# An eight-stage transformer tower on one core: a product unit moved from POOL to DVE, a skewed store cut in two, constants prepared earlier

## The chip, the cores and the metric

One core of a Trainium2 chip. The time is that of the whole kernel on the device, in microseconds (us); less is better.

## What is computed

The input x is 64 x 64 x 125 (sequences, channels, tokens). Five residual parts follow one another: a convolutional tokenizer, full attention, an expert-choice mixture of experts, attention over a fixed list of offsets, and a top-1 mixture of experts. The fourth part is the one that the change is mostly about. Cut to what matters:

```python
OFFSETS = [0, 1, ..., 32, 48, 64, 96, 128, ...]     # those of 125 and more never apply here
j = pos[None, :] - deltas[:, None]                   # key position = query position - offset
valid = j >= 0
km = k[:, :, jc] * (1.0 + scale_embed)[None, None, :, None, :]
scores = einsum('bhnd,bhond->bhon', q, km) / sqrt(HD) + eff_pb      # one score per offset o
attn = softmax(where(valid, scores, -inf), axis=2)                  # over the 36 offsets
out = einsum('bhon,bhond->bhnd', attn, v[:, :, jc]) * if_gain
h = h + (out * sigmoid(x @ W_gate + b_gate)) @ W_out + b_out
```

The last part gives each token to one expert: `h = relu(xf @ W1[e] + b1[e]) @ W2[e] + b2[e]`, times the router's score.

## The kernel before

`STAGES` lists eight stages, each a block of five programs, one for each engine: PE (matmul), DVE (vector), ACT (scalar), POOL (GpSimd) and SP (which only issues DMAs). All engines meet between two stages. They are, with their starts in the profiled execution: tokenizer (0 us), attention (86.4), router logits (384.4), choose (439.4), expert choice (597.4), offset attention (818.6), dispatch (1278.1) and top1 (1401.1). Within a stage all order is by semaphores, and each engine runs its own list in order. A stage's semaphores are cleared by SP at the start of the next stage (`clear_old`, L89 to L91), ahead of SP's first DMA of it.

**Offset attention** (L1619) takes the 64 sequences in 16 groups g of four. Group g is worked on over several "turns", and in turn g the engines do, side by side:

- Products for group g. For each of 36 offsets q times the shifted k, one row per feature, is made by DVE (`products_of`, L2201, reading q from PSUM and k from SBUF) or by POOL (L1865, both from SBUF). The offsets are cut into 9 units: chunk 0 (offsets 32 to 17) and chunk 1 (16 to 1) have four units each, with four offsets each in one instruction. Chunk 2 is the "far" chunk, offsets 0, 48, 64 and 96, one unit of four instructions of 500, 308, 244 and 116 columns. `UNITS` (L1644) says who makes each unit. Units 0, 2, 3 and 4 are DVE's; 1, 5, 6, 7 and 8 are POOL's. PE sums the products over each head's features (`sums`, L1925, line L1939 in the profile), in the order 0 to 8.
- PE's queries of group g+1 into the one PSUM tile p_q, which waits until DVE's products of g are done (`queries`, L1901); keys and transposes of g+1; ACT copies q, k and the others to SBUF.
- Group g-1: DVE adds the bias (`add_bias`, L2216), PE turns the scores, DVE takes off the maximum (L2222, L2227), ACT takes exp. SP then stores the 125 x 36 x 32 probabilities to DRAM along diagonals (`along_diagonals`): one DMA for the 33 near offsets (L1806, 125 rows of 33 pieces of 128 bytes) and three for far ones (L1809). When they have landed it loads them back as dense matrices in four blocks of rows, 0 to 32, 32 to 64, 64 to 96, 96 to 125 (`as_matrices`, L1819).
- Group g-2: PE multiplies values with the dense matrices (`values`, L1956, line L1968 in the profile), after the loads. Groups g-3 and g-4: division, gate, output projection, and the addition to H.

At the stage's start SP loads H (4,000 KB in ten DMAs, L1791), and ACT's queue issues 13 DMAs of weights (L2075, L2077). DVE, ACT and PE each wait for all 13 (L2281, L2079, L1887). DVE then splits the biases into three bf16 parts and builds the scaled table `sum_w` (L2283 to L2313), and only after that takes the moments of group 1. POOL masks the bias table in between.

**Expert choice** (L1376) gathers rows by indirect DMA from POOL (L1462), runs two matmul layers, and adds the results to h_rows with indirect DMAs (L1475), 64 of each. **Top1** (L2693) goes over 40 tiles of 256 rows. SP waits for the result that frees a buffer (L2755), reads the tile's row from SBUF into a register (L2747) and loads the rows (L2748); PE turns them (L2779) and multiplies them with the expert's weights.

## Time and profile before

| | us |
|---|---|
| median of 3 runs | 1596.55 (1595.90 to 1599.22) |
| the profiled execution's own time | 1596.98 |
| its span, first to last instruction | 1595.1 |
| busy: PE, POOL, DVE, ACT | 1074.5, 1001.7, 884.7, 575.6 |
| offset stage, 818.6 to 1278.1 | 459.5 |

A timeline row gives the start, the length (of several instructions of one kind, x their number), the engine, the line and the tiles, and in brackets the idle time ahead of it with what ended it. A row of a group gives shape, count, busy time and mean ns of one, then the idle time ahead of the group and its releasers. A row of waits gives the waiting instruction, what it waited for, us in total, times, and the longest. A row of a stretch gives for PE, PE's weight loads, DVE, ACT and POOL the busy us and the number of instructions, then the granted clock of TensorE as a share of 2.4 GHz, the mean busy share of the core's 16 DMA engines and GB/s.

### The profile page before, as it was taken

The numbers are of one execution on the slowest core, as the hardware profiler recorded it, in microseconds if no ns is written. First come the engines' busy times: TensorE is split into PE (matmuls) and PEld (weight loads), VectorE is DVE, ScalarE is ACT, GpSimd is POOL, SyncE is SP. The second block draws the span as 40 slices with busy tenths as digits, with TensorE's granted clock in tenths as the row PEclk, the third lists the DMA queues.
The fourth block names the chain that finished last, engine by engine and source line by source line (L and its number), as shares of the span: only waits on it lengthen the run. The fifth ranks groups of instructions, "written<-read, shape, count | busy, mean of one in ns | idle before, by whom it ended". The sixth has DMA issues, their size and how long they took to land. (4 is left out here: it accounts for less than half of the span.)

```text
span 1595.1 us, 29637 instructions
## 1 busy us (share of the span) xinstructions
PE 1074.5 (67%) x8217; PEld 710.6 (45%) x8217; DVE 884.7 (55%) x2349; ACT 575.6 (36%) x1629; POOL 1001.7 (63%) x929
## 2 busy tenths in 40 slices
PE   5438988986611117665606799999998555369996
PEld 4415555554111114444502355555455355257875
DVE  4738888886867971111115676676676143224442
ACT  2339888883100222221202333333332044134442
POOL 4948787783300557777747897887895057724454
PEclk9859999997855557888857999999999755579998
DMA  2120000001600104434360444344344242523331
GB/s 65 45 84 26 1 0 0 0 1 48 165 7 0 7 2 101 68 54 65 36 114 13 68 80 83 61 83 84 61 84 85 48 165 83 149 67 88 87 91 37
DMA packets 159872, 96.00 MB, mean 60 GB/s; under 512 B 99577, under 2 KB 152325, under 8 KB 158660
## 3 DMA queue, kind: packets, MB, share of 16 engines
q1 hardware_dynamic: 141077, 73.68, 21.4%
q0 software_dynamic: 16896, 21.23, 6.5%
q8 instruction: 30, 0.49, 0.1%
q10 hardware_dynamic: 1839, 0.36, 0.1%
q14 instruction: 30, 0.25, 0.1%
HBM read 53.95 MB, written 42.22 MB: 60 GB/s over the span
## 5 line engine op out<-in xcount | busy, mean ns | idle before, releaser
L1865 POOL TENSOR_TENSOR oa_prod_pool<-oa_q,oa_k 128x1680 f32<-128x1680 f32 (+7 forms) x128 | 297.3, 2365 | 54.2 <-ACT oa_q L2101 42.1
L510 POOL TENSOR_TENSOR at_probs<-at_probs,at_inv_sum 125x500 f32<-125x500 f32 x128 | 127.8, 1019 | 44.9 <-DVE at_inv_sum L790 44.7
L2764 POOL DMA_INDIRECT out_dram<-tp_result,tp_token x80 | 83.0, 1038 | 110.1 <-DVE tp_result L2873 97.9
L2208 DVE TENSOR_TENSOR oa_prod_dve<-oa_p_q,oa_k 128x1728 f32<-128x1728 f32 (+1 forms) x64 | 127.9, 2003 | 6.9 <-ACT oa_k L2108 6.8
L1968 PE MATMUL oa_p_zk<-oa_dense,oa_v_ones 125*32 125x125 f32 x1024 | 91.7, 529 | 38.9 <-DMA oa_dense<-diagonals 38.4
L1475 POOL DMA_INDIRECT h_rows<-ec_y,ec_rows_out x64 | 100.6, 1572 | 24.3 <-issue 22.9
L1164 POOL TENSOR_TENSOR ch_numbers<-ch_hot_lo,ch_seq_no 125x2048 bf16<-125x2048 bf16 x8 | 42.5, 5314 | 105.5 <-DVE ch_hot_lo L1359 105.5
L2836 ACT ACTIVATE tp_hidden<-tp_p_hidden,tp_now 128x256 f32<-128x256 f32 x160 | 70.5, 473 | 74.3 <-PE tp_p_hidden L2789 74.3
L710 ACT ACTIVATE at_probs<-at_p_s,at_neg_top 125x125 f32<-125x125 f32 x256 | 91.5, 402 | 0.0
L1551 ACT ACTIVATE ec_hidden<-ec_p_hidden,ec_b_now 128x512 f32<-128x512 f32 x64 | 43.6, 687 | 122.9 <-PE ec_p_hidden L1508 122.6
L707 ACT ACTIVATE at_probs<-at_p_s,at_neg_top 125x125 f32<-125x125 f32 x256 | 72.6, 374 | 41.9 <-DVE at_neg_top L779 41.8
L779 DVE TENSOR_REDUCE at_neg_top<-at_p_s 125x4 f32<-125x500 f32 x128 | 79.7, 664 | 11.1 <-PE at_p_s L589 10.9
L589 PE MATMUL at_p_s<-at_k_heads,at_q 64*125 64x500 f32 x256 | 72.5, 641 | 19.6 <-ACT at_probs L710 9.3
L2799 PE MATMUL tp_p_y<-tp_now,tp_hidden 128*128 128x128 f32 x640 | 79.9, 278 | 0.4
L600 PE MATMUL at_p_st<-ident,at_probs 125*125 125x125 f32 x512 | 76.7, 289 | 3.5 <-issue 2.9
L2789 PE MATMUL tp_p_hidden<-tp_xT,tp_now 128*128 128x256 f32 x320 | 77.7, 387 | 1.1 <-ACT tp_xT L2828 0.6
L1968 PEld LDWEIGHTS oa_p_zk<-oa_dense,oa_v_ones 125*32 125x32 f32 x1024 | 42.2, 141 | 79.0 <-DMA oa_dense<-diagonals 31.5
L2799 PEld LDWEIGHTS tp_p_y<-tp_now,tp_hidden 128*128 128x128 f32 x640 | 74.5, 192 | 5.8 <-issue 5.5
L1462 POOL DMA_INDIRECT ec_x<-z_rows,ec_rows_in x64 | 61.5, 961 | 23.3 <-issue 17.1
L2489 POOL DMA_INDIRECT slot_rows<-di_rows,di_slot x64 | 62.2, 972 | 21.1 <-issue 20.8
L1939 PE MATMUL oa_p_sc<-oa_prod_pool,oa_sum_w 128*32 128x372 f32 (+19 forms) x640 | 68.9, 525 | 4.6 <-POOL oa_prod_pool L1865 4.6
L600 PEld LDWEIGHTS at_p_st<-ident,at_probs 125*125 125x125 f32 x512 | 62.5, 190 | 19.5 <-issue 17.9
(352 smaller groups left out, 2653.7 us busy)
## 6 DMA issues: line engine op xcount, KB each, us to landing
tp_rows<-slot_rows SPq DMA_DIRECT2D x40, 258.0 KB, 2.8
diagonals<-oa_probs SPq DMA_DIRECT2D x16, 515.6 KB
oa_dense<-diagonals SPq DMA_DIRECT2D x16, 500.0 KB
oa_dense<-diagonals SPq DMA_DIRECT2D x16, 372.0 KB
experts<-in_m_pack_dram SPq DMA_DIRECT2D x1, 4112.0 KB, 17.1
ec_w<-in_e_w_dram SPq DMA_DIRECT2D x16, 256.0 KB, 3.4
diagonals<-at_zeros SPq DMA_DIRECT2D x2, 1953.1 KB
oa_dense<-diagonals SPq DMA_DIRECT2D x16, 244.0 KB
```

The costliest lines, as they stand in the source:

```text
L510: pool.tensor_tensor(probs[f][:], probs[f][:], over(inv_sum[:, b, half * HALF:(half + 1) * HALF], L, 2), ALU.mult).then_inc(divided, 1)
L600: last = pe.transpose(p_st[f % 2][:, j, :], probs[f][:, j, :], T.ident[0:L, 0:L])
L707: last = act.activation(probs[f][:, j, :], scores_of(p, f)[:, j, :], ACT.Exp, bias=neg_top[:, b, h:h + 1], scale=-1.0)
L710: last = act.activation(probs[f][:, j, :], scores_of(p, f)[:, j, :], ACT.Exp, bias=neg_top[:, b, h:h + 1], scale=-1.0, accum_out=row_sum[: ...
L779: dve.tensor_reduce(neg_top[:, b, half * HALF:(half + 1) * HALF], scores_of(p, f), AX_X, ALU.min).then_inc(top_done, 1)
L1475: pool.indirect_dma_start(out=T.h_rows, out_offset=bass.IndirectOffsetOnAxis(ap=rows_out[:, s:s + 1], axis=0), in_=y[p][:, s, :], in_offse ...
L1865: last = pool.tensor_tensor(prod_pool[SLOT[u]][:, a:e, :, lo:L], query_window(q_sb[p], e - a, lo), key_window(p, e - a, first, lo), ALU.mult)
L1968: last = pe.matmul(p_zk[32 * q:32 * q + 32, 2 * j + half, :], v_ones[p][:, b, h, :], dense[p][:, :, b * NH + h], start=True, stop=True)
L2208: last = dve.tensor_tensor(prod_dve[SLOT[u]][:, a:e, :, lo:L], query_window(p_q, e - a, lo), key_window(p, e - a, first, lo), ALU.mult)
L2764: pool.indirect_dma_start(out=T.out_rows, out_offset=bass.IndirectOffsetOnAxis(ap=token[a][:, s:s + 1], axis=0), in_=result[a][:, s, :], i ...
L2789: pe.matmul(p_hidden[c][:, 0:TILE], now[a][:, W1 + c * 128:W1 + (c + 1) * 128], xT[p][:], start=True, stop=True).then_inc(hidden_made, 1)
L2799: last = pe.matmul(p_y[p][:, s, :], hidden[p][:, c, s * 128:(s + 1) * 128], now[a][:, W2 + c * D:W2 + (c + 1) * D], start=(c == 0), stop=( ...
```

## The change

1. Unit 8 (the far chunk) is DVE's, made between units 3 and 4; POOL keeps units 1, 5, 6 and 7.
2. The store of near offsets is two DMAs, of rows 0 to 112 and 112 to 125. The dense load's last block is cut at row 112, too. The far stores stay.
3. The offset stage's weights are loaded by ACT's queue, and its tables built by DVE, in the expert-choice stage. The bias table is cleared and masked by POOL in the choose stage, two stages before its use. The waits for them in the offset stage are gone.
4. `clear_old` comes behind SP's first DMAs in attention, router, choose, expert choice, offset attention and top1. (In dispatch it comes behind two small ones.)
5. In top1, SP reads the row of a tile before it waits for its buffer.
6. `moments` waits for the previous group's shift before the statistics, no longer between statistics and aggregation.

```diff
-            T.clear_old(sp)
             sp.dma_start(logit[:], T.logits.rearrange("e (r c) -> (e r) c", r=R)).then_inc(loaded, 16)
+            T.clear_old(sp)
...
+            pool.memset(offset_bias[:], 0.0).then_inc(bias_masked, 1)
...
+            for c in range(NCH - 1):
+                pool.affine_select(out=offset_bias[:, c, :], in_=offset_bias[:, c, :], compare_op=ALU.is_ge, fill=-1e30,
...
         @block.scalar
         def _(act):
+            for dst, src in ((T.o_w_qk[:], t["o_wqkv"][:, 0:2 * D].rearrange("d (j e) -> d j e", j=2)),
...
+                act.dma_start(dst, src).then_inc(offset_in, 16)
...
+            clear_offsets()
             dve.wait_ge(biases_in, 32)
             take_weights(0, 0)
             keep_xT(0, 0, 0)
             keep_xT(0, 0, 1)
+            prepare_offsets()
             steps(0, 0)
...
     UNITS = [("dve", 0, 3), ("pool", 0, 0), ("dve", 0, 2), ("dve", 0, 1),
-             ("dve", 1, 3), ("pool", 1, 2), ("pool", 1, 1), ("pool", 1, 0), ("pool", 2, 0)]
+             ("dve", 1, 3), ("pool", 1, 2), ("pool", 1, 1), ("pool", 1, 0), ("dve", 2, 0)]
+    BLOCKS = ((0, 32), (32, 64), (64, 96), (96, 112), (112, L))
-    DVE_UNITS = [u for u in range(NU) if UNITS[u][0] == "dve"]
+    DVE_UNITS = [0, 2, 3, 8, 4]
+    POOL_UNITS = [1, 5, 6, 7]
...
-                sp.dma_start(bass.AP(d.tensor, (PAD - OFF_LOCAL) * row, [[row + col, L], [row, NLOC], [1, BH]]),
-                             probs[p][:, 0:NLOC].rearrange("n o b h -> n o (b h)")).then_inc(skewed[p], 16)
+                for lo, hi in SPANS:
+                    sp.dma_start(bass.AP(d.tensor, (PAD - OFF_LOCAL) * row + lo * (row + col),
+                                         [[row + col, hi - lo], [row, NLOC], [1, BH]]),
+                                 probs[p][lo:hi, 0:NLOC].rearrange("n o b h -> n o (b h)")).then_inc(skewed[p], 16)
...
-                for m in range(0, L, 32):
-                    e = min(m + 32, L)
+                for m, e in BLOCKS:
...
-            pe.wait_ge(weights_in, 16 * 13)
-            pe.wait_ge(scaled, 7)
-            pe.wait_ge(split, 8)
...
+                if at_least(g, 1):
+                    T.wait_alone(dve, shift_done, g)
                 for b in range(GB):
                     dve.bn_stats(stats[:, b, :], T.H[:, g * GB + b, :]).then_inc(stats_done, 1)
                 T.wait_alone(dve, stats_done, GB * (g + 1))
-                if at_least(g, 1):
-                    T.wait_alone(dve, shift_done, g)
...
                     products_of(g, p, DVE_UNITS[3])
+                    products_of(g, p, DVE_UNITS[4])
                     add_bias(g, p, 0)
...
             moments(0)
-            dve.wait_ge(weights_in, 16 * 13)
...
                 row = sp.value_load(T.tile_row[0:1, bass.ds(i, 1)], min_val=0, max_val=EMPTY_TILE)
+                if at_least(w, 1):
+                    sp.wait_ge(result_done, i - 3)
                 sp.dma_start(rows[a][:], T.slot_rows[bass.ds(row, TILE), :].rearrange("(s n) c -> n s c", n=128)
                              ).then_inc(rows_in[a], 16)
```

The new functions `clear_offsets` and `prepare_offsets` hold the memsets of L2182 to L2187 (without that of the bias) and the steps of L2283 to L2313, word for word but for names.

**DVE in a turn of offset attention**, from the third unit to the biases; 128x16x106 is unit 3, 128x16x124 unit 4. Before:

```order
L2208 TENSOR_TENSOR oa_prod_dve<-oa_p_q,oa_k 128x16x106
L2194 BN_STATS oa_stats<-H 125x6 x4
L2199 BN_AGGR oa_mv<-oa_stats 125x2 x4
L2208 TENSOR_TENSOR oa_prod_dve<-oa_p_q,oa_k 128x16x124
L2216 TENSOR_TENSOR oa_biased<-oa_p_sc,oa_bias 128x500 x3
```

and in the changed kernel:

```order
L2256 TENSOR_TENSOR oa_prod_dve<-oa_p_q,oa_k 128x16x106
L2244 BN_STATS oa_stats<-H 125x6 x4
L2247 BN_AGGR oa_mv<-oa_stats 125x2 x4
L2256 TENSOR_TENSOR oa_prod_dve<-oa_p_q,oa_k 128x500
L2256 TENSOR_TENSOR oa_prod_dve<-oa_p_q,oa_k 128x4x77
L2256 TENSOR_TENSOR oa_prod_dve<-oa_p_q,oa_k 128x4x61
L2256 TENSOR_TENSOR oa_prod_dve<-oa_p_q,oa_k 128x4x29
L2256 TENSOR_TENSOR oa_prod_dve<-oa_p_q,oa_k 128x16x124
L2264 TENSOR_TENSOR oa_biased<-oa_p_sc,offset_bias 128x500 x3
```

Four instructions now stand ahead of unit 4, on which PE's sums of unit 4 and its queries wait.

**SP in the loop of offset attention**, one group. Before:

```order
L1806 DMA diagonals<-oa_probs 125x33x32
L1809 DMA diagonals<-oa_probs 125x32 x3
L73 ISA x2
L1819 DMA oa_dense<-diagonals 32x4000
L1819 DMA oa_dense<-diagonals 32x2976
L1819 DMA oa_dense<-diagonals 32x1952
L1819 DMA oa_dense<-diagonals 29x928
```

and in the changed kernel:

```order
L1889 DMA diagonals<-oa_probs 112x33x32
L1889 DMA diagonals<-oa_probs 13x33x32
L1893 DMA diagonals<-oa_probs 125x32 x3
L79 ISA x2
L1902 DMA oa_dense<-diagonals 32x4000
L1902 DMA oa_dense<-diagonals 32x2976
L1902 DMA oa_dense<-diagonals 32x1952
L1902 DMA oa_dense<-diagonals 16x928
L1902 DMA oa_dense<-diagonals 13x416
```

The blocks of 125 and of 29 rows have become two each; nothing else moved.

**SP in the loop of top1**, one tile; the wait is that for the buffer (rl_stats_done is a name that its semaphore had in an earlier stage). Before:

```order
L2747 ISA [waits rl_stats_done]
L2747 TENSOR_LOAD tile_row
L2747 ISA x2
L2748 ISA
L2748 DMA tp_rows<-slot_rows 128x2x258
```

and in the changed kernel:

```order
L2762 TENSOR_LOAD tile_row
L2762 ISA x2
L2764 REGISTER_ALU
L2765 ISA [waits rl_stats_done]
L2765 DMA tp_rows<-slot_rows 128x2x258
```

The wait has moved from ahead of the read to just ahead of the DMA's own step.

## Rows read from the trace of the kernel before

**Rows 1.** Waits, whole span: us in total, times, longest

```profile
PE oa_p_sc L2049 <- DVE oa_sum_w L2307: 53.8, 1, 53.8
```

**Rows 2.** PE's timeline, last sums of turns 1 and 15: start, length

```profile
888.11 3.25 PE L1939 MATMUL oa_p_sc<-oa_prod_pool,oa_sum_w 128*32 128x444 f32 x32
1225.48 3.25 PE L1939 MATMUL oa_p_sc<-oa_prod_pool,oa_sum_w 128*32 128x444 f32 x32
```

**Rows 3.** Groups by line, PE, 900 to 1229 us

```profile
L1968 PE MATMUL oa_p_zk<-oa_dense,oa_v_ones 125*32 125x125 f32 x896 | 80.3, 528 | 18.6 <-DMA oa_dense<-diagonals 18.2 <-ACT oa_k L2108 0.5
```

**Rows 4.** Busy time in a stretch: engines, clock, DMA share, GB/s

```profile
1060.00:1083.00 23.00, 22.85 (x196) 12.35 (x192) 16.73 (x33) 7.58 (x19) 20.06 (x12) 1.00 0.45 79
```

**Rows 5.** DVE's and PE's timelines, one turn

```profile
1063.21 1.95 DVE L2208 TENSOR_TENSOR oa_prod_dve<-oa_p_q,oa_k 128x1728 f32<-128x1728 f32 x1
1074.30 2.22 DVE L2208 TENSOR_TENSOR oa_prod_dve<-oa_p_q,oa_k 128x1984 f32<-128x1984 f32 x1
1079.88 1.04 PE L1939 MATMUL oa_p_sc<-oa_prod_dve,oa_sum_w 128*32 128x448 f32 x8
1086.42 1.96 DVE L2208 TENSOR_TENSOR oa_prod_dve<-oa_p_q,oa_k 128x1728 f32<-128x1728 f32 x1
```

**Rows 6.** Groups by line and shape, 840 to 1250 us

```profile
L1865 POOL TENSOR_TENSOR oa_prod_pool<-oa_q,oa_k 128x500 f32<-128x500 f32 x16 | 20.4, 1272 | 0.0
L2208 DVE TENSOR_TENSOR oa_prod_dve<-oa_p_q,oa_k 128x1984 f32<-128x1984 f32 x16 | 35.4, 2215 | 0.0
L2208 DVE TENSOR_TENSOR oa_prod_dve<-oa_p_q,oa_k 128x1696 f32<-128x1696 f32 x16 | 30.7, 1917 | 0.0
```

**Rows 7.** PE's timeline, last sums of turn 0

```profile
869.09 1.85 PE L1939 MATMUL oa_p_sc<-oa_prod_pool,oa_sum_w 128*32 128x500 f32 x8 [2.12 <-POOL oa_prod_pool L1865]
```

**Rows 8.** SP's timeline: a skewed store, its loads, the last store

```profile
1071.75 0.27 SPq L1806 DMA_DIRECT2D diagonals<-oa_probs  x1
1084.53 1.55 SPq L1819 DMA_DIRECT2D oa_dense<-diagonals  x4
1234.84 0.27 SPq L1806 DMA_DIRECT2D diagonals<-oa_probs  x1
```

**Rows 9.** Busy time in three single microseconds of DMA traffic

```profile
1067.00:1068.00 1.00, 1.00 (x11) 0.98 (x9) 1.00 (x1) 0.58 (x2) 1.00 (x2) 1.00 0.06 26
1076.00:1077.00 1.00, 1.00 (x16) 0.56 (x14) 1.00 (x2) 0.00 (x0) 1.00 (x2) 1.00 0.51 54
1247.00:1248.00 1.00, 1.00 (x12) 0.96 (x9) 0.00 (x0) 0.58 (x1) 0.00 (x0) 1.00 0.10 11
```

**Rows 10.** PE's timeline, values of the last group

```profile
1261.87 2.89 PE L1968 MATMUL oa_p_zk<-oa_dense,oa_v_ones 125*32 125x125 f32 x32 [13.12 <-DMA oa_dense<-diagonals]
```

**Rows 11.** Start of the offset stage: timelines of POOL, DVE and ACT

```profile
818.55 3.43 POOL L1832 MEMSET oa_dense<- 125x4000 f32 x1 [4.73 <-POOLq L1388]
823.74 0.81 DVE L2194 BATCH_NORM_STATS2 oa_stats<-H 125x6 f32<-125x128 f32 x4
843.79 0.20 POOL L1848 TENSOR_TENSOR oa_var_eps<-oa_mv,eps 125x4 f32<-125x4 f32 x1 [16.95 <-DVE oa_mv L2199]
845.51 1.65 ACT L2087 ACTIVATE oa_z<-H,oa_shift_by,oa_rstd 125x128 f32<-125x128 f32 x4 [7.75 <-POOL oa_shift_by L1854]
850.58 18.37 POOL L1865 TENSOR_TENSOR oa_prod_pool<-oa_q,oa_k 128x1680 f32<-128x1680 f32 x8 [1.74 <-ACT oa_k L2108]
```

**Rows 12.** Expert-choice stage: timelines of DVE and POOL

```profile
620.15 0.30 DVE L1575 COPY ec_weight<-ec_x 128x8 f32<-128x8 f32 x1 [7.27 <-DMA ec_x<-z_rows,ec_rows_in]
630.46 1.64 POOL L1475 DMA_INDIRECT h_rows<-ec_y,ec_rows_out  x1 [1.05 <-issue]
```

**Rows 13.** SP's semaphore clears ahead of the last stage

```profile
L91 SPq EVENT_SEMAPHORE_RANGE_CLEAR  x36: 25/25/40, 1401.1 to 1403.6; - x36
```

**Rows 14.** Groups by line, PE, 1410 to 1586; SP's row read

```profile
L2779 PE MATMUL tp_p_xT<-ident,tp_rows 128*128 128x128 f32 x78 | 15.9, 286 | 9.5 <-DMA tp_rows<-slot_rows 9.1 <-issue 0.2
L2747 SPq TENSOR_LOAD <-tile_row x40: 263/268/310, 1403.6 to 1569.8; - x40
```

More of the change, by code:

```diff
@@ L37 @@
 SPARE = EMPTY_TILE + TILE
+NO = len(OFFS)
+CHUNK = 16
+NCH = (NO + CHUNK - 1) // CHUNK
+LAST = NO - CHUNK * (NCH - 1)
 class Tower:
@@ L1158, in _ @@
             pool.wait_ge(consts, 10)
+            pool.memset(offset_bias[:], 0.0).then_inc(bias_masked, 1)
+            pool.wait_ge(bias_masked, 1)
+            for c in range(NCH - 1):
+                pool.affine_select(out=offset_bias[:, c, :], in_=offset_bias[:, c, :], compare_op=ALU.is_ge, fill=-1e30,
+                                   base=NH * (CHUNK * c - OFF_LOCAL), pattern=[[NH, L]],
+                                   channel_multiplier=1).then_inc(bias_masked, 1)
+            for i in range(1, LAST):
+                rows, far = slice(32 * i, 32 * i + 32), OFFS[CHUNK * (NCH - 1) + i]
+                pool.wait_ge(bias_masked, NCH - 1 + i)
+                pool.affine_select(out=offset_bias[rows, NCH - 1, :], in_=offset_bias[rows, NCH - 1, :],
+                                   compare_op=ALU.is_ge, fill=-1e30, base=-far, pattern=[[1, L]],
+                                   channel_multiplier=0).then_inc(bias_masked, 1)
+            pool.wait_ge(bias_masked, NCH + LAST - 1)
             def number_sequences(c, p):
@@ L1166, in number_sequences @@
                                    ALU.mult).then_inc(seq_numbered, 1)
-            with pool.Fori(0, NCH // 2) as k:
+            with pool.Fori(0, CHUNKS // 2) as k:
                 for p in range(2):
@@ L1206, in _ @@
                 sums(zeros[:, 0:HI], zeros[:], e, start=True, stop=False)
-            with pe.Fori(0, NCH // 2) as k:
+            with pe.Fori(0, CHUNKS // 2) as k:
                 for p in range(2):
@@ L1393, in ps @@
             return ctx.enter_context(nc.psum_tensor(name, shape, dt))
+        T.o_w_qk = T.sb("o_w_qk", [D, 2, D])
+        T.o_w_vg = T.sb("o_w_vg", [D, 2, D])
+        T.o_w_out = T.sb("o_w_out", [D, D])
+        T.o_b_qk = T.sb("o_b_qk", [D, 2])
+        T.o_bias_rows = T.sb("o_bias_rows", [128, 4, D], BF16)
+        T.o_ones_rows = T.sb("o_ones_rows", [128, GT], BF16)
+        T.o_sum_w = T.sb("o_sum_w", [D, NO, 4 * NH])
+        w_out = sb("ec_w_out", [D, D])
+        gain = sb("ec_gain", [D, 1])
+        biases = sb("ec_biases", [3, 4, D])
+        rest = sb("ec_rest", [3, 4, D])
+        part = [sb(f"ec_part{i}", [3, 4, D], BF16) for i in range(2)]
+        bias_acc = sb("ec_bias_acc", [3, 4, D])
+        shift = sb("ec_shift", [D, NO])
+        pos_bias = sb("ec_pos_bias", [128, NCH])
+        cosines = sb("ec_cosines", [128, NCH])
+        amp = sb("ec_amp", [128, 1])
+        bias_col = sb("ec_bias_col", [128, NCH])
         w1 = [sb(f"ec_w1{p}", [D, F]) for p in range(2)]
@@ L1657, in ps @@
             return ctx.enter_context(nc.psum_tensor(name, shape, dt))
[L1659 to L1679 removed]
+        w_qk, w_vg, w_out_scaled, b_qk = T.o_w_qk, T.o_w_vg, T.o_w_out, T.o_b_qk
+        bias_rows, ones_rows, sum_w, bias = T.o_bias_rows, T.o_ones_rows, T.o_sum_w, T.offset_bias
         stats = sb("oa_stats", [L, GB, 6])
@@ L1832, in _ @@
             pool.memset(dense[1][:], 0.0).then_inc(cleared, 1)
-            pool.wait_ge(bias_steps, 1)
-            for c in range(NCH - 1):
-                pool.affine_select(out=bias[:, c, :], in_=bias[:, c, :], compare_op=ALU.is_ge, fill=-1e30,
-                                   base=NH * (CHUNK * c - OFF_LOCAL), pattern=[[NH, L]],
-                                   channel_multiplier=1).then_inc(masked, 1)
-            for i in range(1, LAST):
-                rows, far = slice(32 * i, 32 * i + 32), OFFS[CHUNK * (NCH - 1) + i]
-                pool.wait_ge(masked, NCH - 2 + i)
-                pool.affine_select(out=bias[rows, NCH - 1, :], in_=bias[rows, NCH - 1, :], compare_op=ALU.is_ge,
-                                   fill=-1e30, base=-far, pattern=[[1, L]], channel_multiplier=0).then_inc(masked, 1)
             def rstd_of(g):
@@ L2180, in _ @@
                 dve.memset(k_sb[i][:, 0:PAD], 0.0)
[L2181 to L2187 removed]
+                dve.memset(v_ones[i][:], 1.0).then_inc(cleared, 1)
             def moments(g):
```

182 lines of the change are left out of this document (80 added, 102 removed).

## The prediction

> **What bounds the kernel now.** I read the waits of the whole span first, then the offset stage, since it holds most of what is edited: 459.5 us of the span, with three parts.
>
> The *start*: PE waits 53.8 us for sum_w [rows 1]. The stage opens at 818.55, DVE takes group 0's moments at 823.74, yet POOL gets group 1's only at 843.79, because DVE sits out the 13 weight loads and the preparation. Group 1 is normalized at 845.51, and POOL's first product begins at 850.58 [rows 11].
>
> The *turns*: PE's last sums of turn 1 end at 888.11+3.25 = 891.36, those of turn 15 at 1228.73 [rows 2]: 337.4 us for 14 turns. In them PE waits 18.2 us for dense matrices [rows 3], so 319.2/14 = 22.8 us a turn is PE's own. That PE, not POOL, sets the pace shows in a turn without such a wait: PE is busy 22.85 of 23 us at full clock, POOL 20.06 [rows 4].
>
> The *tail*: the last values wait 13.12 us for their loads and start at 1261.87 [rows 10]; the stage ends at 1278.1, 16.2 us later.
>
> A difference of 0.2%, 3.2 us, is about what a measurement of this kernel can tell from no change. The sum is made against the profiled execution's 1596.98 us (0.4 above the median).
>
> **Part 1, the far unit.** POOL loses four instructions, the first 1.27 us [rows 6]; its turn becomes some 3.3 us shorter, where it already has 3 to spare. DVE gains them. DVE's price: 288 columns more cost 2215-1917 = 298 ns, so 1.03 ns a column and about 0.17 us fixed [rows 6]. The four of 500, 308, 244 and 116 columns give 1.21+0.68 = 1.9 us. Upper bound: POOL's own price, 3.3. Lower: 1.2, no fixed cost. I take 1.9, as the DVE rows do the same operation on the same tiles.
>
> Is it hidden? From DVE's first product (1063.21) to the end of unit 4 (1076.52) are 13.3 us, now 15.2. PE comes to sums 4 at 1079.88, 3.4 us after unit 4, and from there to DVE's next first product (1086.42) are 6.5 [rows 5]. The DVE-PE loop is thus 15.2+6.5 = 21.7 us, under PE's 22.8. The cover is 1.1 us; were it gone, every further us would count in 12 turns. Queued behind it on DVE are the bias of chunk 0 and the division of group g-2. Both come 1.9 us later, and PE asks for both only after sums 4. So steady turns: 0.
>
> Turn 0 is POOL's. Its last sums start at 869.09, 2.12 us late and at half clock [rows 7]; without unit 8 they follow at once, 2 to 3 us sooner. Turn 1 is DVE's and gives 1.9 back. Gain **0.7**.
>
> **Part 2, store and loads.** A group's store is issued at 1071.75 and its loads at 1084.53, 12.8 us later [rows 8]. While it runs, DMA moves 54 GB/s; late in the stage one engine alone moves 11 of such data (share 0.10 with 0.51) [rows 9]. So the 125-row store runs on about five of 16 engines, and its 563 KB take 10.4 of the 12.8 us. The end of the dense load shows share 0.06 and 26 GB/s [rows 9]: the 29-row block sits on one engine, 105 KB in 4 us. With 112 rows on 16 engines the store's data take between 10.4 us (no gain) and 10.4x5/16 = 3.3. I take 4.4, near the proportional end, since a lone engine's 11 is a fifth of 54: the engines are the limit. The load loses about 3.6 of 11.1 us.
>
> Store and loads then take 14.4 us instead of about 24, and 20.8 if only the load gains. Both are below a turn, so all 18.2 us of PE's waits go: **18.2**. Next late is PE itself.
>
> In the tail, the last store is issued at 1234.84 and its values start at 1261.87 [rows 8, 10], 27.0 us later; a leftover of group 14's 29-row block holds up one engine there for about 3. New: 2.4+4.4 for the store and 7.6 for the load, 14.4. Gain **12.6**; bounds 6.6 (store data unchanged) and 13.7.
>
> The rows say that splitting rows by 112 and 13 brings more engines in. The Trainium skill ("DMA: Bandwidth & Descriptors", Rules for kernel authors) advises against two transfers to disjoint partition ranges, since both would spread over the same 16 engines and serialize. By that rule the sum would be 6 us less; this trace's 0.51 against 0.10 speaks against its premise here.
>
> **Part 3, the constants.** New start: H's first piece is there by 823.74 at the latest, and by 822 at an estimate, as issue no longer waits for clears. The second moments now wait for the first shift (part 6), so two passes of moments (1.2 us) and POOL's chain of 1.72 (843.79 to 845.51) follow, 5.9 us, then the 5.07 from 845.51 to 850.58 [rows 11]. That gives 833.0; I add 1 us for PE at half clock, as it has done little by then. 834 against 850.58: **16.5**. Bounds 13 (H late, all of PE slow) and 18.
>
> What it costs elsewhere: DVE does the preparation (some 6.4 us) in expert choice, right after group 0's transposes, where it sits 7.27 us waiting until 620.15 [rows 12]; if the loads land late, results come 1 to 3 us later, but POOL adds them only from 630.46, 4 us after they are made. Price 0, and 3 if that cover were gone. ACT's 13 issues and POOL's masks (2 us, ahead of nothing that waits in choose) lie in idle time: 0.
>
> **Part 4, the clears.** 36 clears take 2.5 us ahead of top1 [rows 13], 0.07 each. Top1's first load moves ahead of all: **2.4**. In attention 19 stand before weights that POOL waits for, in choose 11 before the logits: **1.1** and **0.7**. In router and expert choice nothing early waits for SP: 0. The offset stage's are in part 3.
>
> **Part 5, top1.** PE waits 9.1 us for tiles' rows, in 16 waits. SP's read takes 0.27 us [rows 14] and about as much again in register steps; out of the loop, each wait loses up to 0.55. Gain **7.0**, bounds 3 (only the read) and 9.1.
>
> **Sum.** 0.7+18.2+12.6+16.5+2.4+1.1+0.7+7.0 = 59.2: 1596.98-59.2 = **1537.8 us**.
>
> **The rivals.**
> A. *The split store does not run faster* (the writes of 128 bytes are the limit, not the engines). For: no row has such pieces on 16 engines. Against: 54 to 11. The turns keep their gain, the tail loses 6: 1544. Chance 0.14.
> B. *DVE becomes the bound.* At POOL's price (3.3 us) the loop is 23.1, 0.3 over PE's turn; with waits on handoffs perhaps 1 us in each of 13 turns, and turn 1 loses 1.4: about 1552. For: the cover is 1.1 us. Against: DVE's rows scatter by less than 0.1 us. Chance 0.12.
> C. *More than I count*: waits between PE's instructions that the rows book as busy go too, and top1 gains all: 1530. Chance 0.08.
> D. *Slower: PE's clock falls in the turns.* PE now stands still for 18.2 us of them; without that it works through. Its 8 sums take 1.85 us at half clock [rows 7] against 1.04 [rows 5]. A turn at half clock costs 0.78x22.8 = 17.8 us, so from 3.4 such turns on everything is lost; five give 1627. Against: 1.00 was granted with PE busy 99% [rows 4]. Chance 0.02.
> E. *The change doesn't do what it says*: PE's dense waits had another cause and the start is held by H itself: within 3 us of before. Chance 0.01.
>
> **How the numbers follow.** Forecast 0.63, rivals as above. Its own range adds the bounds: 1532 to 1547. The range takes in A, most of B and C: 1528 to 1555. Faster 0.97, same 0.01, slower 0.02.
>
> **What would show it.** Part 1: POOL's turn without pieces of 500 columns, DVE's four at 1.9 us in sum, turns of 22.8 us. Part 2: DMA share near 1 and over 100 GB/s in the store (rival A: 54), loads issued 6 to 8 us after it, no single-engine end, PE's waits for oa_dense near 0 but for the tail. Part 3: first product 15.5 us after the stage opens. Parts 4, 5: first load of top1 at once, PE's waits for rows under 3 us. Wrong: turns over 23.2 us with PE waiting for oa_prod_dve (B), a granted clock under 0.95 in turns (D), or an expert-choice stage more than 3 us longer.

## The result, and the profile after

The changed kernel takes 1537.57 us (median of 4 runs, 1534.39 to 1539.26) against 1597.62 us before in the same comparison: a ratio of 0.9622, with a 95% interval of 0.9602 to 0.9642. The forecast was 1537.8 us. The gain is 60.05 us, against a sum of 59.2. The terms of that sum did not all come out as written, as the pieces show.

The table cuts the profiled executions (spans 1595.1 and 1535.0 us) at the same instructions: POOL's first one of choose, of expert choice, of the offset stage and of dispatch, POOL's first product, the end of PE's last sums of turns 1 and 15, and PE's first transpose of top1.

| piece | before | after | gain | forecast |
|---|---|---|---|---|
| start to choose | 439.4 | 438.4 | 1.0 | 1.1 |
| choose | 158.0 | 157.8 | 0.2 | 0.7 |
| expert choice | 221.1 | 223.9 | -2.8 | 0 |
| offset stage, to POOL's first product | 32.0 | 16.3 | 15.7 | 16.5 |
| first product to last sums of turn 1 | 40.8 | 39.2 | 1.6 | 0.7 |
| last sums of turn 1 to those of turn 15 | 337.4 | 319.9 | 17.5 | 18.2 |
| from there to the next stage | 49.4 | 36.2 | 13.2 | 12.6 |
| dispatch and top1's first load | 129.0 | 126.9 | 2.1 | 2.4 |
| top1 from its first transpose | 188.0 | 176.4 | 11.7 | 7.0 |

The start of the offset stage, timelines of POOL, DVE, POOL, ACT and POOL (start and length in us), which answer to [rows 11]:

```profile
820.15 3.43 POOL L1915 MEMSET oa_dense<- 125x4000 f32 x1 [4.73 <-POOLq L1412]
823.21 0.87 DVE L2244 BATCH_NORM_STATS2 oa_stats<-H 125x6 f32<-125x128 f32 x4 [0.58 <-DMA H<-h_rows]
828.20 0.20 POOL L1920 TENSOR_TENSOR oa_var_eps<-oa_mv,eps 125x4 f32<-125x4 f32 x1 [1.89 <-ACT oa_z L2140]
829.91 1.65 ACT L2140 ACTIVATE oa_z<-H,oa_shift_by,oa_rstd 125x128 f32<-125x128 f32 x4 [1.86 <-POOL oa_shift_by L1926]
836.47 15.33 POOL L1937 TENSOR_TENSOR oa_prod_pool<-oa_q,oa_k 128x1680 f32<-128x1680 f32 x4 [3.23 <-ACT oa_k L2161]
```

The second moments' chain starts at 828.20 in place of 843.79, and the first product at 836.47, 16.3 us after the stage opens.

The turns. First PE's timeline at the last sums of turns 1 and 15, as in [rows 2], then PE's groups from 863 to 1195 us, as in [rows 3]:

```profile
874.70 1.00 PE L2007 MATMUL oa_p_sc<-oa_prod_dve,o_sum_w 128*32 128x500 f32 x8
1194.58 1.00 PE L2007 MATMUL oa_p_sc<-oa_prod_dve,o_sum_w 128*32 128x500 f32 x8
```

```profile
L2036 PE MATMUL oa_p_zk<-oa_dense,oa_v_ones 125*32 125x125 f32 x896 | 80.2, 528 | 1.6 <-ACT oa_k L2161 1.6
L2007 PE MATMUL oa_p_sc<-oa_prod_dve,o_sum_w 128*32 128x308 f32 (+5 forms) x584 | 71.4, 511 | 5.7 <-DVE oa_prod_dve L2256 5.6
```

The wait for oa_dense is gone from the turns. What is left is 5.6 us for DVE's products, nearly all in turn 1. Busy time in one turn and in two single microseconds, as in [rows 4, 9] (PE, weight loads, DVE, ACT, POOL, clock, DMA share, GB/s):

```profile
1079.60:1102.80 23.20, 23.05 (x199) 12.37 (x192) 18.38 (x37) 7.80 (x20) 17.02 (x9) 1.00 0.43 80
1094.00:1095.00 1.00, 1.00 (x11) 0.20 (x9) 1.00 (x4) 0.80 (x2) 1.00 (x1) 1.00 0.99 146
1100.00:1101.00 1.00, 1.00 (x10) 0.40 (x3) 0.00 (x0) 0.00 (x0) 0.00 (x0) 1.00 1.11 256
```

PE is busy 23.05 of 23.20 us. POOL has fallen to 17.0 us and DVE risen to 18.4. The second line lies in the near store: the DMA share is 0.99 at 146 GB/s, where 0.51 and 54 GB/s stood. The third lies in the dense load, with a share of 1.11 at 256 GB/s. The share is thus no count of busy engines: it compares like transfers. SP's timeline, one turn and the tail, and PE's last values, as in [rows 8, 10]:

```profile
1091.49 3.90 SPq L1889 DMA_DIRECT2D diagonals<-oa_probs  x2
1098.46 2.13 SPq L1902 DMA_DIRECT2D oa_dense<-diagonals  x5
...
1201.68 3.91 SPq L1889 DMA_DIRECT2D diagonals<-oa_probs  x2
1208.66 2.13 SPq L1902 DMA_DIRECT2D oa_dense<-diagonals  x5
```

```profile
1217.36 2.89 PE L2036 MATMUL oa_p_zk<-oa_dense,oa_v_ones 125*32 125x125 f32 x32 [8.97 <-DMA oa_dense<-diagonals]
```

From store to loads are 7.0 us in a turn (12.8 before), and as many in the tail. The values start 15.7 us after the last store, in place of 27.0. The issue of the two near stores holds SP for 3.9 us, of which 3.5 are the second one's, behind the first. Before, the near store took 0.27 us to issue and the three far ones behind it 10.0. That hold has shrunk with the store. Behind the values, too, the stage is shorter: 14.4 us from 1217.36 to its end, 16.3 before.

The far unit on DVE, as a group by shape and as the timeline of DVE and PE (the x5 is the far unit's four and unit 4), which answer to [rows 5, 6]:

```profile
L2256 DVE TENSOR_TENSOR oa_prod_dve<-oa_p_q,oa_k 128x500 f32<-128x500 f32 x16 | 10.4, 648 | 0.0
```

```profile
1093.93 3.67 DVE L2256 TENSOR_TENSOR oa_prod_dve<-oa_p_q,oa_k 128x500 f32<-128x500 f32 x5
1099.61 1.04 PE L2007 MATMUL oa_p_sc<-oa_prod_dve,o_sum_w 128*32 128x448 f32 x8
```

Five instructions take 3.67 us, and unit 4 is 2.21 of them ([rows 6] had 2215 ns): the far unit costs 1.5 us, not 1.9. Unit 4 ends at 1097.60, 2.0 us before PE comes to it.

Expert choice, timelines of DVE and POOL, which answer to [rows 12]:

```profile
596.23 0.19 POOL L1506 COPY ec_rows_in<-chosen 128x8 int32<-128x8 int32 x1 [6.88 <-POOLq L1027]
611.35 0.94 POOL L1509 DMA_INDIRECT ec_x<-z_rows,ec_rows_in  x1 [0.30 <-issue]
612.46 0.67 DVE L1682 TENSOR_TENSOR ec_rest<-ec_biases,ec_part 3x512 f32<-3x512 f32 x1
612.59 1.36 POOL L1509 DMA_INDIRECT ec_x<-z_rows,ec_rows_in  x1 [0.30 <-issue]
630.31 1.64 POOL L1522 DMA_INDIRECT h_rows<-ec_y,ec_rows_out  x1 [1.05 <-issue]
```

Top1: PE's first transposes, and the group of all, as in [rows 14]:

```profile
1358.64 0.69 PE L2796 MATMUL tp_p_xT<-ident,tp_rows 128*128 128x128 f32 x2 [28.91 <-DMA tp_rows<-slot_rows]
```

```profile
L2796 PE MATMUL tp_p_xT<-ident,tp_rows 128*128 128x128 f32 x80 | 16.3, 286 | 30.0 <-DMA tp_rows<-slot_rows 29.4 <-issue 0.4
```

Of the 30.0 us of idle time 28.9 stand ahead of the stage's first transpose: PE then waits for rows 0.5 us in all, where it was 9.1.

### The profile page after: what moved, and what is told of

Its sections match the earlier page's. It is cut to its first block and busy times, and to the rows that moved or that the text cites. A ratio compares the mean times of both kernels' runs of the same rounds, so it can differ in the third digit from the quotient of the medians.

```text
span 1535.0 us, 29658 instructions
## 1 busy us (share of the span) xinstructions
PE 1070.5 (70%) x8217; PEld 709.2 (46%) x8217; DVE 906.3 (59%) x2412; ACT 574.5 (37%) x1629; POOL 955.2 (62%) x866
## 5 line engine op out<-in xcount | busy, mean ns | idle before, releaser
L1937 POOL TENSOR_TENSOR oa_prod_pool<-oa_q,oa_k 128x1680 f32<-128x1680 f32 (+1 forms) x64 | 247.7, 3903 | 83.8 <-ACT oa_q L2154 66.9
L2256 DVE TENSOR_TENSOR oa_prod_dve<-oa_p_q,oa_k 128x1728 f32<-128x1728 f32 (+7 forms) x128 | 151.1, 1224 | 8.7 <-ACT oa_k L2161 8.7
L1522 POOL DMA_INDIRECT h_rows<-ec_y,ec_rows_out x64 | 102.1, 1596 | 24.3 <-issue 23.0
L786 DVE TENSOR_REDUCE at_neg_top<-at_p_s 125x4 f32<-125x500 f32 x128 | 79.7, 664 | 11.2 <-PE at_p_s L596 11.0
L2007 PE MATMUL oa_p_sc<-oa_prod_dve,o_sum_w 128*32 128x384 f32 (+19 forms) x640 | 78.6, 515 | 10.4 <-DVE oa_prod_dve L2256 10.3
L1509 POOL DMA_INDIRECT ec_x<-z_rows,ec_rows_in x64 | 62.5, 977 | 23.2 <-issue 17.1
L2505 POOL DMA_INDIRECT slot_rows<-di_rows,di_slot x64 | 62.2, 972 | 21.1 <-issue 20.8
L451 DVE COPY at_probsT<-at_p_st 125x500 f32<-125x500 f32 x96 | 61.8, 671 | 16.2 <-PE at_p_st L607 13.0
```

The source lines that it names most:

```text
L786: dve.tensor_reduce(neg_top[:, b, half * HALF:(half + 1) * HALF], scores_of(p, f), AX_X, ALU.min).then_inc(top_done, 1)
L1522: pool.indirect_dma_start(out=T.h_rows, out_offset=bass.IndirectOffsetOnAxis(ap=rows_out[:, s:s + 1], axis=0), in_=y[p][:, s, :], in_offse ...
L1937: last = pool.tensor_tensor(prod_pool[SLOT[u]][:, a:e, :, lo:L], query_window(q_sb[p], e - a, lo), key_window(p, e - a, first, lo), ALU.mult)
L2007: last = pe.matmul(scores[:, :, OFFS[j]:L], sum_w[:, j, :], buf[:, i, :, OFFS[j]:L], start=(u == 0 or UNITS[u - 1][1] != c), stop=(u == LA ...
L2256: last = dve.tensor_tensor(prod_dve[SLOT[u]][:, a:e, :, lo:L], query_window(p_q, e - a, lo), key_window(p, e - a, first, lo), ALU.mult)
```

## The experiments

The runs were made in three groups, each beside the kernel before: the four of the store and the loads (before 1597.18 us), those of the far unit with the first of the constants (1595.24), and all others (1599.17). Beside the change it took 1597.62. The change itself was not run again in them, so "over the change" below is the difference of two medians from different groups, and known to some 2 us. Where less counts, the pieces of the traces decide.

### The skewed store and the dense loads

**Both, alone.** The kernel before with `SPANS` in the near store and the fifth block in the load, and nothing else:

```diff
-                sp.dma_start(bass.AP(d.tensor, (PAD - OFF_LOCAL) * row, [[row + col, L], [row, NLOC], [1, BH]]),
-                             probs[p][:, 0:NLOC].rearrange("n o b h -> n o (b h)")).then_inc(skewed[p], 16)
+                for lo, hi in SPANS:
+                    sp.dma_start(bass.AP(d.tensor, (PAD - OFF_LOCAL) * row + lo * (row + col),
+                                         [[row + col, hi - lo], [row, NLOC], [1, BH]]),
+                                 probs[p][lo:hi, 0:NLOC].rearrange("n o b h -> n o (b h)")).then_inc(skewed[p], 16)
...
-                for m in range(0, L, 32):
-                    e = min(m + 32, L)
+                for m, e in ((0, 32), (32, 64), (64, 96), (96, 112), (112, L)):
```

> The kernel before, with only the near store cut in rows 0 to 112 and 112 to 125 and the last dense block cut at 112. The forecast's theory (the two transfers were slow for want of engines, and PE's waits for dense matrices hang on nothing else): store to loads 12.8 us before, about 7 now; the turns lose all of their 18.2 us of waits, the tail 12.6; 1597.6 - 30.8 = about 1567 us. Rival (the waits in the turns had another cause, the far stores or the unit order, and only the tail gains): about 1585 us. Second rival (freed of the loads, PE at once waits for POOL, which still has the far unit: 20.1 us busy of 23.2): turns over 24 us and about 1575.

Measured: 1567.66 us against 1597.18, ratio 0.9812 (0.9795 to 0.9829), 29.5 us. PE's groups from 865 to 1265 us:

```profile
L1969 PE MATMUL oa_p_zk<-oa_dense,oa_v_ones 125*32 125x125 f32 x1024 | 91.7, 528 | 10.2 <-DMA oa_dense<-diagonals 8.6 <-ACT oa_k L2109 1.5
L1940 PE MATMUL oa_p_sc<-oa_prod_pool,oa_sum_w 128*32 128x436 f32 (+3 forms) x616 | 65.4, 520 | 4.6 <-POOL oa_prod_pool L1866 4.6
```

All that is left of the waits for oa_dense is the one of 8.6 us in the tail. Steady turns are 23.2 us though POOL still has the far unit. So the forecast's theory holds, and neither rival does.

**The load alone** (only the second half of that diff).

> The kernel before, with only the last dense block cut at row 112; the store stays one DMA of 125 rows. The forecast's theory: store 12.8 us and load about 8, together 20.8, are below a turn of 23.2, so the turns' 18.2 us of waits go with this half alone; the tail, in which store and load stand in a row, loses 3 for the load and 3 for the left-over block: about 1597.6 - 24.2 = 1573 us. Rival (load and store only help together, since half a gain leaves the transfer pair over PE's turn): 3 to 6 us of gain in the turns, some 1587 us.

Measured: 1576.41 us, ratio 0.9867 (0.985 to 0.9883), 20.8 us, 3.4 less than expected.

**The store alone** (only the first half).

> The kernel before, with only the near store cut at row 112; the dense load keeps its 29-row block on one engine. The forecast's theory: store to loads 7 us in place of 12.8, load still 11.1, sum 18.1, under a turn: the waits in the turns vanish (18.2) and the tail loses 5.8: about 1597.6 - 24 = 1574 us; the sum of this and the load alone is then far more than both together (30.8). Rival (the page's rule: two transfers of disjoint rows spread over the same engines and serialize): store to loads stays 12.8 us, time within 2 us of before.

Measured: 1573.57 us, ratio 0.9841 (0.9816 to 0.9866), 23.6 us. PE's group of values from 865 to 1265 us, of the load alone and of the store alone:

```profile
L1967 PE MATMUL oa_p_zk<-oa_dense,oa_v_ones 125*32 125x125 f32 x1024 | 91.6, 528 | 18.0 <-DMA oa_dense<-diagonals 16.5 <-ACT oa_k L2107 1.5
```

```profile
L1970 PE MATMUL oa_p_zk<-oa_dense,oa_v_ones 125*32 125x125 f32 x1024 | 91.7, 528 | 13.1 <-DMA oa_dense<-diagonals 11.5 <-ACT oa_k L2110 1.5
```

14.8 of the 16.5 us, and all of the 11.5, lie in the tail. Either half takes nearly all of the waits out of the turns: 20.8 + 23.6 = 44.4 us apart, 29.5 together. In the turns only the sum of store and load against PE's turn counts, and each half alone brings it below: turns 1 to 15 take 322.3 us with the load alone, 319.9 with the store alone and 319.9 with both (337.4 before). In the tail both lie in a row, and there each half counts: from the last sums to the next stage 42.3 and 39.9 us, and 35.8 with both (49.4 before). The halves save 7.1 and 9.5 us there, both together 13.6, a little less than the sum.

**Cut at row 115.** As the store alone, with another cut:

```diff
-                for lo, hi in SPANS:
+                for lo, hi in ((0, 115), (115, L)):
```

> The kernel before, with the near store cut in rows 0 to 115 and 115 to 125: two DMAs as in the change, but 115 is 5 x 23. The theory that the number of rows sets the number of engines (here 5, as for 125): store to loads stays about 12 to 13 us, DMA moves about 54 GB/s in it, and the time stays within 3 us of before. Rival (it is the second DMA that helps, whatever the rows): store to loads 7 us and about 1574 us, as with rows 0 to 112 and 112 to 125.

Measured: 1594.4 us (median of 10), ratio 0.998 (0.9967 to 0.9994), 2.8 us. SP's timeline of one turn, and a single microsecond in the store:

```profile
1072.87 8.78 SPq L1807 DMA_DIRECT2D diagonals<-oa_probs  x2
1085.26 1.55 SPq L1821 DMA_DIRECT2D oa_dense<-diagonals  x4
```

```profile
1078.00:1079.00 1.00, 1.00 (x18) 0.50 (x14) 0.83 (x3) 0.00 (x0) 1.00 (x2) 1.00 0.51 54
```

12.4 us from store to loads, and 54 GB/s at a share of 0.51: two DMAs by themselves help next to nothing, and the number of rows decides. Going from 54 to 146 GB/s is a factor of 2.7, from 5 to 16 engines it would be 3.2. The trace does not name the engines; their number is worked out from the rates. The Trainium skill ("DMA: Bandwidth & Descriptors", Why a DMA increments its semaphore by 16 and not by 1) says that a DMA runs on the largest number of engines up to 16 that divides the slowest dimension of both its sides. That is 5 for 125 and for 115 rows, 16 for 112, 13 for 13 and 1 for 29, and the rates of the four measured cases agree: 54 GB/s for 125 and for 115 rows, 146 for 112, 26 for the 29-row block of the dense load [rows 9]. The rule for kernel authors on the same page, not to bother with two disjoint transfers, does not hold where the one transfer has 125 rows: the store alone gained 23.6 us.

### The far unit

**Back on POOL.** The changed kernel with

```diff
-             ("dve", 1, 3), ("pool", 1, 2), ("pool", 1, 1), ("pool", 1, 0), ("dve", 2, 0)]
+             ("dve", 1, 3), ("pool", 1, 2), ("pool", 1, 1), ("pool", 1, 0), ("pool", 2, 0)]
...
-    DVE_UNITS = [0, 2, 3, 8, 4]
-    POOL_UNITS = [1, 5, 6, 7]
+    DVE_UNITS = [0, 2, 3, 4]
+    POOL_UNITS = [1, 5, 6, 7, 8]
...
-                    products_of(g, p, DVE_UNITS[4])
```

> The changed kernel with the far unit given back to POOL. The forecast's theory (PE sets the pace, POOL has 3 us to spare even with the unit): steady turns stay at 23.2 us; turn 0, which is POOL's, becomes some 3.2 us longer and turn 1, which is DVE's, 1.7 shorter; about 1.5 us more than the change, 1539 us. Rival (with PE's waits for dense matrices gone, POOL is next in line and the move is what lets PE run through): turns of over 23.6 us with PE waiting for oa_prod_pool, 1545 us or more.

Measured: 1539.88 us (1537.40 to 1541.24), ratio 0.9661 (0.9641 to 0.9681): 2.3 us over the change, less than the two intervals can tell apart. Busy time from 1080 to 1103 us:

```profile
1080.00:1103.00 23.00, 22.85 (x193) 12.02 (x192) 16.90 (x32) 7.57 (x19) 20.22 (x12) 1.00 0.41 77
```

PE's turn is as full with POOL at 20.2 us as with 17.0. The piece from the first product to the next stage is 398.1 us, 2.9 over the change; POOL's first three turns take 60.2 us in place of 57.3, and all others 23.2 in both. So the move is worth some 3 us, at the start alone: turn 0, from POOL's first product to PE's last sums, takes 20.4 us with the unit on POOL and 17.1 on DVE.

**Made twice and three times by DVE.** The changed kernel; n is 1 and 2, and the results of the extra products are not used:

```diff
+                if u == 8:
+                    for i in range(n):
+                        if i or at_least(g, 1):
+                            T.wait_alone(dve, spare_done, n * g + i)
+                        for a, e, first, lo in runs_of(u):
+                            again = dve.tensor_tensor(spare[:, a:e, :, lo:L], query_window(p_q, e - a, lo),
+                                                      key_window(p, e - a, first, lo), ALU.mult)
+                        again.then_inc(spare_done, 1)
                 last.then_inc(dve_prods, 1)
```

> The changed kernel with the far unit's four products made a second time by DVE, into a spare tile, ahead of unit 4: 1.8 to 1.9 us more of DVE in each turn. The loop theory (DVE's first product to unit 4, then PE's sums 4, the queries and back: 14.6 + 6.7 = 21.3 us in the changed kernel, 1.9 under PE's 23.2): the loop becomes 23.2, just at PE's turn; PE waits for oa_prod_dve by 0 to 0.5 us a turn; with 1.9 in turn 1 the time is 2 to 7 us over the change: 1540 to 1545 us. Rival (DVE has 5 us idle in a turn and only its busy time counts): only turn 1's 1.9 us, and no waits in steady turns.

> The changed kernel with the far unit's four products made two more times by DVE, 3.8 us more of DVE in each turn (22 us busy of 23.2). The loop theory: 21.3 + 3.8 = 25.1 us, 1.9 over PE's turn, in 13 or 14 turns, and 3.8 in turn 1: about 28 us over the change, 1566 us. Rival (busy time alone counts; DVE is busy 22.1 us of 23.2, so it still has room): turns stay at 23.2 and only turn 1's 3.8 us show, 1541 us.

Measured: 1539.68 us (0.9656, 0.9637 to 0.9676) and 1562.81 us (0.981, 0.9787 to 0.9832). With one more set the turns are still 23.2 us. With two more they are 24.5. Busy time of that kernel from 1080 to 1103 us, and DVE's timeline there:

```profile
1080.00:1103.00 23.00, 21.73 (x184) 11.75 (x181) 20.00 (x41) 7.10 (x16) 15.57 (x9) 1.00 0.41 78
```

```profile
1087.12 1.53 DVE L2258 TENSOR_TENSOR oa_prod_dve<-oa_p_q,oa_k 128x500 f32<-128x500 f32 x4
1088.57 3.27 DVE L2265 TENSOR_TENSOR oa_spare<-oa_p_q,oa_k 128x500 f32<-128x500 f32 x8
1091.76 2.21 DVE L2258 TENSOR_TENSOR oa_prod_dve<-oa_p_q,oa_k 128x1984 f32<-128x1984 f32 x1
```

DVE is busy 20.0 of 23 us, and yet the turn is longer: what counts is its loop with PE. A set of four takes 3.27/2 = 1.6 us, so the loop without extra sets is 24.5 - 3.3 = 21.2 us, against 21.7 in the prediction. The cover under PE's turn is 2.0 us, not 1.1. The first of the two runs misses its lower end by 0.3 us, since I took 1.9 us for a set. The second comes within 3 us of its value, but not by the terms expected: in its trace turns 1 to 15 take 19.7 us more (1.9 in each of 13 or 14 was expected), and 7.2 us in place of 3.8 come before them.

### The constants

**In the offset stage again.** The kernel before with all parts but the third; against the change:

```diff
-            clear_offsets()
...
-            prepare_offsets()
...
+            pe.wait_ge(weights_in, 16 * 13)
...
+            act.wait_ge(weights_in, 16 * 13)
...
             moments(0)
+            dve.wait_ge(weights_in, 16 * 13)
```

> The changed kernel with part 3 undone: the 13 weight loads, the bias mask and DVE's preparation are in the offset stage again. The trace of the change has the first product 16.3 us after the stage opens, before 32.0; and its expert-choice stage is 2.9 us longer. Theory (DVE's 6.4 us of preparation and its clearing run beside POOL's indirect DMAs, which are the bound of expert choice, and slow them): both go back, 15.7 - 2.9 = 12.8 us more than the change, 1550 us, and expert choice takes 221.2 us again. Rival (expert choice is longer for another cause, such as the later clears or where tiles lie): 15.7 us more, 1553 us, and expert choice stays at 224.

Measured: 1549.33 us (1547.68 to 1552.18), ratio 0.9722 (0.9698 to 0.9745): 11.8 us over the change. The first product comes 32.8 us after the stage opens, 16.5 more than in the change, and expert choice takes 221.35 us (223.92 in the change). POOL's first scatter is 33.05 us after that stage opens (33.03 before, 34.08 in the change). The time alone does not decide between 12.8 and the rival's 15.7: taken against each group's own before, it is 14.1 in place of 11.8. The two stages do: 16.5 less 2.6 us is 13.9, and with the preparation gone the longer expert choice is gone. The theory holds.

**Prepared late.** The changed kernel with

```diff
-            clear_offsets()
             dve.wait_ge(biases_in, 32)
...
-            prepare_offsets()
             steps(0, 0)
...
             weigh(E // 2 - 1, 1, 1)
+            clear_offsets()
+            prepare_offsets()
```

> The changed kernel with DVE's clearing and preparation of the offset constants behind its last piece of work in expert choice, where DVE otherwise has nothing to do for 28 us, in place of ahead of and behind the first transposes. Theory A (DVE and POOL hinder one another wherever both work on SBUF while POOL's indirect DMAs are the bound): the 1 us lost ahead of the first scatter (33.0 to 34.1 us from the stage's opening) goes, but about as much comes back near the stage's end: within 1 us of the change. Theory B (only the wait of group 0's gather behind a busy DVE costs): 1 to 3 us less than the change, 1535 to 1536.5 us, first scatter at 33.05 us and the stage 221.2 to 222.5 us long.

Measured: 1535.41 us (1534.74 to 1536.02), ratio 0.9607 (0.9587 to 0.9627), which overlaps with that of the change. POOL's timeline of expert choice, the first scatter and one beside the preparation that DVE does from 790.24 on:

```profile
595.63 0.19 POOL L1506 COPY ec_rows_in<-chosen 128x8 int32<-128x8 int32 x1 [6.68 <-POOLq L1027]
628.67 1.64 POOL L1522 DMA_INDIRECT h_rows<-ec_y,ec_rows_out  x1 [1.05 <-issue]
...
793.64 1.97 POOL L1522 DMA_INDIRECT h_rows<-ec_y,ec_rows_out  x1 [0.31 <-issue]
```

The first scatter is at 33.04 us after the opening again, but the stage takes 223.6 us, as in the change. Over all runs here: without preparation in expert choice 221.1 to 222.6 us (6 kernels), with it early 222.8 to 224.4 (6), with it late 223.5 and 223.6. The first two ranges nearly touch, and their means are 221.8 and 223.7. So the preparation costs about 2 us there wherever it stands. That is theory A's way; the 2.2 us of the medians are not accounted for by this stage, and I do not call this version faster.

**Small stores first**, on top of that, in the offset stage:

```diff
+                for j in range(NLOC, NO):
+                    sp.dma_start(bass.AP(d.tensor, (PAD - OFFS[j]) * row, [[row + col, L], [1, BH]]),
+                                 probs[p][:, j].rearrange("n b h -> n (b h)")).then_inc(skewed[p], 16)
-                for lo, hi in SPANS:
+                for lo, hi in SPANS[::-1]:
...
-                for j in range(NLOC, NO):
```

> The same as the run with the late preparation, and in the offset stage the small stores go first: the three far ones and the 13 rows, then the 112 rows. In the change they come last and run for some 2 us at a DMA share of 0.53 and below behind the large one. Theory (the small ones fit beside the large one): store to loads 6 us in place of 7.0, which counts once, in the tail: 1 us less than the run beside it. Rival (the time is that of issuing and of a last store's completion, which all orders have): no difference; in the turns none in either case.

Measured: 1537.03 us (0.9615, 0.9595 to 0.9635). SP's timeline of the tail:

```profile
1201.29 1.03 SPq L1889 DMA_DIRECT2D diagonals<-oa_probs  x3
1202.36 1.65 SPq L1892 DMA_DIRECT2D diagonals<-oa_probs  x2
1209.27 2.14 SPq L1902 DMA_DIRECT2D oa_dense<-diagonals  x5
```

Issuing is quick now, but from first store to loads are 8.0 us in place of 7.0 in the tail (7.2 in a turn). The expectation missed, and its rival too: the order does matter, the other way. The DMA share is 0.37 to 0.47 for the first three microseconds, while the small stores run, and only then 0.93 and 0.98: while the small ones run, the large one does not fill the engines.

### The clears and top1

**Row behind the wait.** The changed kernel with

```diff
+                if at_least(w, 1):
+                    sp.wait_ge(result_done, i - 3)
                 row = sp.value_load(T.tile_row[0:1, bass.ds(i, 1)], min_val=0, max_val=EMPTY_TILE)
-                if at_least(w, 1):
-                    sp.wait_ge(result_done, i - 3)
```

> The changed kernel with only top1's order restored: SP waits for the buffer, then reads the tile's row. The trace of the change has 162.3 us from PE's first transpose to its last product in top1, before 174.0. Theory (all 11.7 are the late row read: 8.6 us of booked waits and 3 of matmuls that run closer behind one another when none has to be restarted): 11.7 us more than the change, 1549 us. Rival, the prediction's own term (each of 16 waits carries 0.3 to 0.55 us of the read, 7 us in all; the rest came with the earlier first loads): 1544.5 us, and PE's waits for rows stay under 9 us.

Measured: 1548.29 us (1547.86 to 1548.97), ratio 0.9685 (0.9665 to 0.9705): 10.7 us over the change. Waits of the last stage:

```profile
PE tp_p_xT L2796 <- DMA tp_rows<-slot_rows: 40.0, 17, 28.8
```

The waits for rows are back, 40.0 - 28.8 = 11.2 us in 16, and top1 takes 188.6 us from its first transpose (176.4). The prediction's own term is refuted: the order of row read and wait alone is worth about 12 us here. From the fifth tile on, PE takes 0.5 to 1.0 us more for each pair of tiles than in the change.

**Clears first.** The changed kernel with `clear_old` ahead of SP's first DMA in every stage.

> The changed kernel with the semaphore clears ahead of SP's first DMAs in every stage again. Theory (each clear costs 0.07 us where a stage waits for its first DMA): attention 1.1 us more, top1 2.4 more, choose 0.7, and the offset stage's first product some 1 us later because H's loads are issued later: 4.2 to 5.2 us over the change, 1542 to 1543 us. Rival (in choose and the offset stage other work is as late, so only attention and top1 count): 3.5 us, 1541 us.

Measured: 1543.16 us (1541.27 to 1543.37), ratio 0.9654 (0.9634 to 0.9674): 5.6 us over the change. In its trace top1's first transpose comes 2.7 us later, counted from dispatch (129.6 against 126.9), the offset stage's first product 1.5 us later, counted from that stage's opening (17.8 against 16.3), and choose opens at 440.0 against 438.4. That opening can't tell 1 us: in the kernel before and in the four runs that change nothing ahead of it, it lies between 437.6 and 440.5. Choose itself has the same length within 0.2 us.

## Why the prediction was right, point by point

- **What bounds the kernel: right.** PE sets the turn. With its waits gone a steady turn is 23.2 us. The 22.8 of the prediction was the mean of 14 turns, of which the first and the last are shorter (20.9 and 20.8 us after); that mean is 22.85 after (319.9/14).
- **Part 1, term 0.7, undersized.** The far unit costs DVE 1.5 us: four instructions one behind the other cost less than four times the fixed 0.17 us that I added to the price of their columns. In one turn of the trace they last 0.64, 0.47, 0.40 and 0.27 us by their own rows, 1.78 in all, yet unit 4 starts 1.45 us after the first of them. The piece to turn 1 gained 1.6 us, and the far unit back on POOL costs 2.9 in the trace. The size stays loose, since in the kernel before and in the four runs that change nothing PE meets up to there this piece takes 39.5 to 42.2 us. The two early turns that gain were right, and so was the 0 for the steady ones: the tripled unit places the loop at 21.2 us.
- **Part 2, terms 18.2 and 12.6: right in the turns, right in the tail by two misses.** 17.5 and 13.2 in the pieces, 29.5 us by the run with both alone against 30.8. The store takes 7.0 us to the loads (forecast 6.8) and the load 8.7 to the values (7.6). So store and load save 11.3 us in the tail (27.0 to 15.7), 1.3 less than the term. The other 1.9 come behind the last values, which the sum did not count: there the granted clock is 0.50 in the last 4 us before, and 1.00 in the last 3 us after, and PE's last eight output matmuls take 1.91 and 1.04 us. PE had waited 13.1 us for those values before, 9.0 after. The argument from single engines is confirmed by the cut at row 115. The 563 KB of the working are those of all 36 offsets, in units of 1,024 bytes; the near store holds 528,000 bytes, 9.8 us at 54 GB/s and not 10.4, which moves the term by 0.2.
- **Part 3, term 16.5: right in the offset stage (15.7), wrong in its zero.** "Results come 1 to 3 us later, but POOL adds them only 4 us after they are made" looked for the cost in the data. But POOL's own list is the bound of expert choice: it is busy for 171.3 of 223.9 us, and 40.1 more are the gaps of 0.3 us and up between its instructions that are booked to no wait. That list lost time: two of its gathers beside DVE's preparation take 1.36 and 1.07 us in place of 0.94, in each of the six kernels with the early preparation (1.06 in one), and in none of the eight without it there. The first scatter comes 33.66 to 34.08 us after the stage opens in the six kernels that prepare early, and 33.01 to 33.09 in the eight that do not, though its data are ready in both. The rest, up to 2 us, comes behind the first scatter, mostly in longer scatters (102.1 us in all against 100.6). What makes them is open: three of the six kernels without preparation have 101.7 to 101.9. The Trainium skill ("SBUF — State Buffer", SBUF: two separate sides) has DVE and GpSimd share a pair of ports, and the descriptors of POOL's DMAs held up behind some DVE instructions. The rows above fit that; whether it is the ports was not tried.
- **Part 4, terms 2.4, 1.1 and 0.7: right for top1, not settled for attention, wrong for choose.** Top1's first load gained 2.1 us in the pieces, and 2.7 came back with the clears first. The 1.1 in attention is less than the opening of choose differs from run to run. The 0.7 in choose did not show. The run with the clears first is 5.6 us over the change, of which 1.5 stand in the offset stage and belong to part 3's term; that the 4.1 left are so near the 4.2 of the sum is no proof of the terms, since 5.6 becomes 4.0 when each is taken against its own before.
- **Part 5, term 7.0, mis-sized.** The mechanism is right: it is the read behind the wait. But it was priced at 0.27 us and register steps, at most 0.55 in each of 16 waits, with an upper bound of 9.1, the booked waits. Both were too low. 11.7 us went, and with the order restored 12.2 came back. The size of one read was about right and the count was wrong: all 36 tiles behind a wait pay, 0.34 us each on average, and not the 16 in which PE is seen to wait. PE's booked waits for rows were 9.1 us before, 0.5 after and 11.2 with the order restored; the 1.5 to 3 us beyond them are booked to no wait of PE. The idle time of its weight loads ahead of the transposes moved along: 17.0, 7.0 and 18.4 us. Rival C named that ("waits that the rows book as busy go too"), and gave it 1530 us, since it took the other terms as they were.
- **The sum** is right to 1 us because misses cancel, and that is luck: top1 gave 4.7 us more than its term, part 1 0.9 and the tail 0.6, while expert choice took 2.8, and the start of the offset stage, the turns and choose fell short by 0.5 to 0.8 each.
- **Rivals.** A fell with the 146 GB/s in the store, B with turns of 23.2 us, D with a granted clock of 1.00 in them, E with the 29.5 us of the store and load alone.

## What to carry to other kernels

Look at the DMA share while one transfer runs: a share that stays at 0.51, or 0.06, as here, where other transfers reach 1 asks whether the number of rows, not the bytes, limits it, and cutting off the odd rows (112 + 13 of 125) gained 5.8 us a store. When two transfers in a row hide beside an engine, compare their sum with its turn: either may be shortened, and only where nothing hides them do both count. A time that a loop pays in front of each load is paid in every round, whether a wait is seen there or not. Move work into a stage only after asking which engine's list bounds that stage, and take what stands between a buffer's release and its load, a register read too, out of that path.
